# VectorE's step in a two-convolution kernel, put in another order

## The diff under test

VectorE's step has another order: low h, y, the maximum, the difference and then a chunk's additions (`chunk_pairs`), where before the difference and `chunk_pairs` came first. The maximum is of the tile before the one whose difference is taken in the step, so it comes one step later, and the loop has one step more. There are three buffers of differences (`DR`) for two. The guess of the quantization step is taken one step later, and its scales are made two steps later.

```diff
--- before.py
+++ after.py
@@ -27,7 +27,7 @@
 TW = 16 + 2 * PITCH
 
 LAG = 3
-XR, HR, YR, OR, RR, DR = 7, 4, 3, 2, 3, 2
+XR, HR, YR, OR, RR, DR = 7, 4, 3, 2, 3, 3
 XAHEAD = 2
 
 
@@ -617,7 +617,7 @@
             for t in range(N + LAG + 1):
                 if t + 1 < N:
                     low(t + 1)
-                if flag is None and t == GUESS + LAG + 2:
+                if flag is None and t == GUESS + LAG + 3:
                     pool.wait_ge(guess_part, 1)
                     nc.gpsimd.partition_all_reduce(guess[:, 1:2], guess[:, 0:1], 128, bass.bass_isa.ReduceOp.max
                                                    ).then_inc(guessed, 1)
@@ -1009,25 +1009,25 @@
                 scales_of(p, nc, sc_link, sc, p.amax[:, :])
                 nc.vector.memset(part[:, 3:4], 0.0).then_inc(scaled, 1)
 
-            for t in range(N + LAG + 2):
-                u = t - LAG - 2
-                if u >= 0:
-                    diff_of(STEPS[u])
-                chunk_pairs(t)
-                if flag is None and t == GUESS + LAG + 3:
-                    dve.wait_ge(guessed, 1)
-                    scales_of(p, nc, sc_link, sc, guess[:, 1:2])
-                    nc.vector.memset(part[:, 3:4], 0.0).then_inc(scaled, 1)
+            for t in range(N + LAG + 3):
+                u = t - LAG - 3
                 if 1 <= t <= N:
                     low(t - 1)
                 if 0 <= t - LAG - 1 < N:
                     y_of(STEPS[t - LAG - 1])
                 if u >= 0:
                     max_of(STEPS[u])
+                if 0 <= u + 1 < N:
+                    diff_of(STEPS[u + 1])
+                chunk_pairs(t)
                 if flag is None and u == GUESS - 1:
                     dve.wait_ge(y_max, GUESS)
                     nc.vector.tensor_reduce(guess[0:INNER, 0:1], maxes[0:INNER, 0:GUESS], op=ALU.max, axis=AX.X
                                             ).then_inc(guess_part, 1)
+                if flag is None and t == GUESS + LAG + 5:
+                    dve.wait_ge(guessed, 1)
+                    scales_of(p, nc, sc_link, sc, guess[:, 1:2])
+                    nc.vector.memset(part[:, 3:4], 0.0).then_inc(scaled, 1)
                 if stage_of(BASE_AT, t, 5) is not None:
                     base_sums(BASE_AT[t - 5])
                 if stage_of(BASE_AT, t, 6) is not None:
```

## The program it belongs to

```python
def _L0_conv_ref(x, w1, b1, w2, b2):
    out = jax.nn.relu(_conv2d_same(x, w1, b1))
    return _conv2d_same(out, w2, b2) + x

def _L1_conv_ref(x):
    x_left = jnp.pad(x[..., :W - 1], ((0, 0), (0, 0), (0, 0), (1, 0)))
    xc = x - x_left
    In_max = jnp.abs(xc).max()
    x1 = part_quant1(xc, In_max, BIT, en=1)      # round(x / lsb) * lsb, lsb a power of two from In_max
    ...
    d = c.reshape(B, Wb, Hb, N, wl * wl).transpose(0, 1, 2, 4, 3)[0]   # 8x8 blocks, image 0
    ...
    base = ATA_inv @ a_base                      # of channels 0 and 1 and a constant
    p = base @ d
    r = jnp.swapaxes(a_base, -1, -2) @ p
    r1 = part_quant1(jnp.swapaxes(r, -1, -2), In_max, BIT, en=1)
    loss_sum = ((d1 - r1) ** 2).sum(-1)
    rr = jnp.where((loss_sum <= LOSS_TH)[..., None], r1, d1)
    ...
    return rr + x_left
```

## Baseline

| | |
|---|---|
| median of three runs | 5055.97 us (5055.81 to 5058.46) |
| profiled execution | 5053.35 us, its span 5051.6 us |
| TensorE matmul busy | 4943.2 us (98%) |
| VectorE busy | 4356.3 us (86%) |
| GpSimd busy | 2958.8 us (59%) |
| ScalarE busy | 2630.0 us (52%) |

### One profiled run, no edit

The page is one execution under the profiler, slowest core; times in us unless marked ns, Lnnn a source line. Parts: engine busy times, 40 slices in busy tenths (PEclk is TensorE's granted clock), DMA queues, the critical chain, the costliest instruction groups (busy, mean ns, idle before and its releaser), DMA issues. The chain is left out here.

```text
span 5051.6 us, 61251 instructions
## 1 busy us (share of the span) xinstructions
PE 4943.2 (98%) x21048; PEld 3978.0 (79%) x21048; DVE 4356.3 (86%) x3619; ACT 2630.0 (52%) x2481; POOL 2958.8 (59%) x1102
## 2 busy tenths in 40 slices
PE   8999999999999999899999999999999999999998
PEld 7787777878787877777788888888888888888886
DVE  6778888888889889999888888888888888888876
ACT  4455555555555555455555555555555555555553
POOL 3243444444444446677666666666666666666665
PEclk9999999999999999999999999999999999999999
DMA  4566665666666656666578888888888888888864
GB/s 129 159 179 176 182 174 150 160 152 162 158 161 159 161 150 166 158 178 175 167 232 261 250 260 262 260 257 253 262 259 254 260 259 255 261 254 256 260 175 130
DMA packets 675193, 1032.47 MB, mean 204 GB/s; under 512 B 206907, under 2 KB 272443, under 8 KB 674875
## 3 DMA queue, kind: packets, MB, share of 16 engines
q1 hardware_dynamic: 674034, 1028.41, 72.0%
q10 hardware_dynamic: 840, 0.07, 0.0%
HBM read 546.32 MB, written 403.88 MB: 188 GB/s over the span
## 5 line engine op out<-in xcount | busy, mean ns | idle before, releaser
L584 POOL TENSOR_TENSOR xl_a<-xt_a,xh_a 128x1024 fp32r<-128x1024 f32 x584 | 1463.7, 2506 | 1960.3 <-ACT xh_a L656 1952.7
L752 PE MATMUL P<-xh_a,w1hn 128*128 128x512 f32 x3456 | 1375.4, 398 | 76.1 <-ACT P L664 71.5
L940 DVE TENSOR_TENSOR diff_a<-yt_a 128x1024 f32<-128x1024 f32 x584 | 1374.9, 2354 | 62.7 <-DMA d_scratch<-diff_a 60.2
L752 PE MATMUL P<-hh_a,w2hn 128*128 128x512 f32 x3456 | 1369.3, 396 | 7.0 <-ACT P L673 3.8
L754 PE MATMUL P<-xl_a,w1hn 128*128 128x512 f32 x3456 | 1372.1, 397 | 0.0
L756 PE MATMUL P<-hh_a,w2ln 128*128 128x512 f32 x3456 | 1370.4, 397 | 0.0
L756 PE MATMUL P<-xh_a,w1ln 128*128 128x512 f32 x3456 | 1368.8, 396 | 0.0
L754 PE MATMUL P<-hl_a,w2hn 128*128 128x512 f32 x3456 | 1365.9, 395 | 0.0
L664 ACT ACTIVATE P<-P,bias,keep 128x1024 f32<-128x1024 f32 x576 | 677.6, 1176 | 1261.9 <-PE P L756 916.0
L594 POOL TENSOR_TENSOR ot_a<-yt_a,rt_a 128x1024 f32<-128x1024 f32 x365 | 1199.1, 3285 | 104.1 <-DVE yt_a L932 103.7
L673 ACT ACTIVATE P<-P,bias,keep 128x1024 f32<-128x1024 f32 x576 | 678.0, 1177 | 1074.1 <-PE P L756 1074.1
(11 more groups left out here) (118 smaller groups left out, 1690.4 us busy)
## 6 DMA issues: line engine op xcount, KB each, us to landing
xt_a<-in_x SPq DMA_DIRECT2D x1168, 192.0 KB, 3.3
out<-ot_a SPq DMA_DIRECT2D x730, 192.0 KB, 2.8
fy_a<-y_scratch SPq DMA_DIRECT2D x96, 1024.0 KB, 5.7
out<-fy_a SPq DMA_DIRECT2D x96, 1024.0 KB, 5.4
y_scratch<-yt_a SPq DMA_DIRECT2D x438, 192.0 KB, 2.7
xt_a<-in_x SPq DMA_DIRECT2D x1168, 64.0 KB, 3.1
rt_a<-rr_scratch SPq DMA_DIRECT2D x365, 192.0 KB, 3.4
hh_a<-hh_a SPq DMA_DIRECT2D x576, 66.0 KB, 2.4
```

Of the source, the lines that this page charges most:

```text
L584: nc.gpsimd.tensor_tensor(out=data(xl, s % 2), in0=xt[:, s % XR, :, :], in1=data(xh, s % 2).bitcast(F32), op=ALU.subtract).then_inc(x_spli ...
L752: nc.tensor.matmul(out, wh[:, k, :], high[:, slot, at:at + W], start=False, stop=False, skip_group_check=True)
L940: nc.vector.tensor_tensor(out=diff[:, d, :, :], in0=yt[:, i, :, 1:W + 1], in1=yt[:, i, :, 0:W], op=ALU.subtract).then_inc(y_diff, 1)
```

## Expected

The prediction took TensorE to set the end, always busy from 2500 us on, with gains or losses only before. Its terms, 9 + 5 + 2.4 - 3, gave about +13 us: 5067 us, range 5040 to 5086 us.

## Measured

Run time stayed within half a per cent, down by 0.27%.

The changed kernel takes 5041.00 us, median of nine runs (5039.22 to 5043.95), against 5054.85 us for the kernel before in runs on the same chip: a ratio of 0.9973 with a 95% interval of 0.9963 to 0.9983. It is faster by 0.27%, some 14 us. The profiled executions have spans of 5051.6 us and 5040.6 us; the traces explain the 11 us between them.

What follows compares the result with a forecast made beforehand.

Steps and rivals of the forecast that it cites:

- 3 us of gain: Before the saturated stretch: the difference's store wait (60.2 us) and most of VectorE's 40.7 us wait for GpSimd's products go, gaining 3 us.
- The additions and the operations behind them share one gap: Between low h's, additions join rounding and error; low h comes 1 to 2 us later before block sums, six places, about 9 us.
- The sum: After maximum and difference end at 1256.7 to 1257.7 us, additions and two operations need 6.1 us; low h at 1262.8 to 1263.8.
- the place that the prediction took apart: Around 1250 us: y at about 1253.2 us, low h at 1262.8 to 1263.8 us, against 1261.72 us before.
- The crowded stretch from 2000 us on: In the saturated stretch, coefficients that GpSimd waits for come after y and difference: a loss of 5 us.
- The tail: At the kernel's end, one more maximum and difference: a loss of 2.4 us.
- The way to a faster end that it named: Saturated stretch: if GpSimd's operations meet VectorE less often, half of the difference's 33 us comes back, giving 5040 us.

## Looking back

### Why the prediction was wrong

The main cause of the gain of 14 us is that in the first pair of images VectorE no longer waits for the store of a difference out of its buffer. In the kernel before it did so 30 times, 60.2 us in all, up to 5.2 us at a time. Three different edits, each taking that wait away by another means, each give the whole gain: a third buffer alone took 5038.46 us, the new order with two buffers 5040.70 us, and the old kernel with nothing but the store issued earlier by the queue 5038.39 us with 4.8 us of the wait left, against 5053 to 5055 us for the kernel before. The changed kernel itself, with the buffer and the order, takes 5041.00 us, no less than with either alone.

**What the prediction said of this wait, and where it failed.** It forecast some 13 us more: 9, 5 and 2.4 us of losses, less 3 us of gain. It saw the 60.2 us and priced them at these 3 us together with most of another wait (VectorE's for GpSimd's products), because both lie "mostly in steps where TensorE loses nothing". That is the step that failed: the term was 12 us and not 3 (52 matmuls more in the first 1000 us, at 0.233 us each), and behind 1000 us the losses came to about 1 us in all (5 matmuls fewer from 1000 to 2500 us). A wait does not have to end in a step where TensorE idles to be paid for by TensorE. Each one put VectorE behind; low h then came late, ScalarE's bias waited for low h (17 times from 250 to 700 us, once after the change), and the lateness had not been worked off when the next block sums came (VectorE's sums over a block base, every 31 steps, at which TensorE stalls in both kernels). The changed kernel was 27 matmuls ahead at 500 us, 37 at 700 us and 52 at 800 us. From 460 to 500 us TensorE was busy for 31.4 us of 40 in the kernel before and for 35.8 us after. Busy time by stretch there, in the kernel before (us, then TensorE matmul, weight load, VectorE, ScalarE, GpSimd with their instructions, the granted clock, DMA share, GB/s):

```profile
460.00:480.00 20.00, 18.57 (x79) 14.47 (x78) 17.57 (x31) 11.84 (x12) 5.93 (x3) 1.00 0.77 187
480.00:500.00 20.00, 12.78 (x46) 9.90 (x45) 19.42 (x26) 5.31 (x6) 8.65 (x4) 0.83 0.61 154
```

The same stretches in the changed kernel:

```profile
460.00:480.00 20.00, 20.00 (x87) 16.18 (x86) 18.94 (x38) 10.56 (x10) 8.03 (x5) 1.00 0.87 205
480.00:500.00 20.00, 15.84 (x56) 12.34 (x55) 18.39 (x21) 8.44 (x8) 5.01 (x3) 0.83 0.58 163
```

The kernel before is idle for 1.4 us already ahead of the stall that both have. The granted clock of the second stretch, 0.83 of 2.4 GHz in both, is a mean of the two levels, 1.2 and 2.4 GHz; TensorE had sat idle in it. There may also be a loop in it: by the program the queue issues the seams (copies of the rows of h that neighbouring steps share) only when low h is there, so a late low h makes the queue late, and a late queue the next store. SyncE's queue waited 35.6 us for low h from 250 to 700 us before and 17.7 us after; how much of the gain goes this way was not measured. Some 3.5 us of the gain lie at the third block sums, from 700 to 800 us (402 matmuls for 387), after the last of these waits. The trace shows VectorE still late there: in the kernel before ScalarE waited 4.3, 4.9 and 2.7 us for low h in the steps ahead, and then 11.7 us behind the sums; in the changed kernel only the last wait is left, with 9.1 us, and with the third buffer alone it is 9.2 us. That this lateness is what the earlier waits had left was not traced step by step.

**The additions and the operations behind them share one gap, which was to cost 1 to 2 us at six places, 9 us in all.** They cost nearly nothing there: from 1000 to 2000 us TensorE does 4174 matmuls for 4181. The sum took the first addition at 2.97 us, its length when it ran beside a GpSimd operation; behind the difference it runs alone and takes 1.21 us, and the wait of 1.85 us for GpSimd's product is gone. So in the place that the prediction took apart, low h comes 8.8 us behind y (1249.80 and 1241.05 us), where the sum put it 9.6 to 10.6 us behind. Against the kernel before this low h is 11.9 us earlier (1261.72 us there), and the y of the step before it 12.1 us earlier (1232.66 for 1244.76 us): the forecast delay of 1 to 2 us is 0.2 us. With the additions put back ahead of low h the changed kernel took 5047.60 us, 6.6 us more: their new place is a gain. The Trainium skill's page "SBUF — State Buffer", section "SBUF: two separate sides", says that VectorE with two SBUF inputs and GpSimd hold a pair of ports by turns for a whole instruction. The trace agrees: in the kernel before, GpSimd's second product ran from 1251.00 to 1252.95 us, and the first addition, of two SBUF tensors, which began at 1251.07 us, ended at 1254.04 us. It took 2.97 us in the median before and 1.21 us after (3.41 to 3.44 us in the last seven chunks), and the maximum, a reduction of one tensor, 1.20 to 1.26 us throughout.

**The crowded stretch from 2000 us on was to cost 5 us, as GpSimd would wait for its coefficients.** From 2000 to 2500 us the two kernels are level (1964 matmuls for 1962), but two opposite effects show there, neither of them the one named. The difference now stands ahead of a chunk's error and chosen blocks (what is left of the fit, and the values picked for the result); ScalarE, which takes them ahead of the bias for the next convolution, waits for them 56.7 us for 14.5 before. With the additions put back ahead of low h the stretch lost 31 matmuls against the changed kernel, some 7 us; with the difference then moved behind the error and the chosen blocks as well, it gained 44, some 10 us, and the time fell from 5047.60 to 5040.27 us, a part of it before this stretch. So the difference's place costs something there and the additions' place gives about as much back, but only the second was tried in the changed kernel itself. Why the additions help there is open: the first of them is no shorter (3.4 us for 3.0). The order as a whole gave nothing in the stretch: with the third buffer alone TensorE did 1978 matmuls in it.

**The tail has one more maximum and difference, 2.4 us.** They are there, but the end is no later for them: TensorE is idle for 21.7 us of what follows 4960 us before and for 21.8 us after. What holds the end was not tried.

**The way to a faster end that it named**, fewer meetings of VectorE with GpSimd in the crowded stretch and 5040 us, gives nearly the measured time by another mechanism; that the two agree is luck. The meetings did become fewer (the differences take 1302.3 us for 1374.9 in all, and with the maxima 191.0 us for 202.3 from 2000 to 2500 us), yet that stretch gained nothing.

### What to carry to other kernels

A wait of an engine that does not bound the kernel is to be followed to what it delays next, and not priced by whether the bounding engine idles in the same step: slack that a wait has eaten is missing at the next peak of work. When a buffer's store holds an engine up, look at when the store is issued before adding a buffer; here a store was issued 14.5 us after its difference had begun, behind loads that could wait, and issuing it earlier gave the whole gain with no more memory and no new order. Two repairs of one wait don't add up, so a change that makes both should be taken apart before the credit is given.

### What the runs showed of the hardware

The issuing queue is a resource of its own here. A step's DMA issues took SyncE some 6.5 us of a step of 8.4 us (from one store of a difference at 397.34 us to the next at 404.06 us it issued without a pause for 6.7 us), and after a chunk's loads the two loads of x alone took 3.46 us to issue, where they took 1.25 us in the step after it. So a store that lands 2.4 us after its issue (median) was issued only 14.5 us after its difference had begun. The Trainium skill's page "DMA: Bandwidth & Descriptors", section "Issuing engines are not separate DMA queues", says that the sequencer's time to initiate a DMA is usually small beside the DMA; here one issue of the store took 0.58 us (median) beside 2.4 us to its landing, a quarter, and the issues of a step came one behind another.
